# First layer: keys stored head by head, their rotation shared by three engines, the fifth convolution input and the step widths projected a block early; the first query weights loaded ahead of the tables

## The chip, the cores and the metric

The kernel runs on one core of one Trainium2 chip. The metric is the device time of one execution in microseconds, the median of three; the kernel before took 2115.05 us (2112.51 to 2116.24).

## The reference, cut to what matters

```
xn = _layernorm(x)                                  # 2048 tokens, width 256
# first layer: a state-space mixer
zxbcdt = einsum(xn, in_proj_w)                      # z 512, xBC 512 + 2*64, dt 4
xBC = silu(causal_depthwise_conv(xBC, conv_w) + conv_b)      # 4 taps
dt = softplus(dt + dt_bias)
y = ssd(x, dt, A, B, C, D_skip) * sigmoid(z)        # chunked scan, carries a state
s = rmsnorm_by_head(y) * norm_w @ o_proj_w
g = silu(quantised_ffn(xn))                         # gate, up, down; 704 hidden
x = x + s * g
xn = _layernorm(x)
# second layer: causal attention, 16 query heads, 4 key heads of 128
q, k = rope(xn @ Wq), rope(xn @ Wk)     # concat[x1*cos - x2*sin, x1*sin + x2*cos]
s = softmax(q k^T * scale) v @ Wo
g = silu(mixture_of_64_experts(xn))                 # top 4
x = x + s * g
```

## The kernel before

The 2048 tokens go through the first layer in four blocks of 512, one after the other. A block projects its normalised input on TensorE (convolution inputs x0 to x4, step widths dt, gates z, feed-forward gate/up), convolves on VectorE, scans in four chunks of 128, and ends with the second layer's keys and values, which are rotated, split into a rounded part and a rest, and stored to DRAM. The projections of a block's x0 to x3 are made ahead, at the end of the block before; x4 and dt come first in the block itself. Jobs on TensorE take eight PSUM banks in turn, so a job waits until the eighth before it has been read out. The convolution's sums lie in the same SBUF as the keys' parts, and the gates z in that of the last key parts and the values, so a block's convolution waits until the keys of the block before have reached DRAM. After the four blocks come the routing of the experts, the loads of the tables and query weights, and eight passes of attention with the experts between them.

Of the kernel before, what the change touches and what calls it, by code (L numbers as in the profile page):

```python
# [10 lines left out]
F32 = mybir.dt.float32  # L11
# [3 lines left out]
ALU = mybir.AluOpType  # L15
# [3 lines left out]
P = 128  # L19
# [72 lines left out]
def build(nc, a, scratch, out):  # L92
    ctx = ExitStack()
    with ctx:
# [68 lines left out]
        xdt, sq = (raw[:, 2 * j:2 * j + 2, TAPS - 1:].rearrange("p v (h i) -> p v h i", h=NH) for j in range(2))  # L163
        ksum = [raw[:, 4, TAPS - 1:], sw("ksum1", [P, BLK])[:]]
        bd = sw("bd", [P, 2, NH, NS])
# [12 lines left out]
        xn1b = wm[:].rearrange("p v h i -> p (v h i)").rearrange("p (k t) -> p k t", t=BLK)  # L178
        ku = sw("ku", [P, BLK])
        sdec = ku[0:NS, :].rearrange("p (h d) -> p h d", h=NH)  # L180

# [126 lines left out]
        next_var, next_root, next_scale = sem("next_var_ready"), sem("next_root_ready"), sem("next_scale_ready")  # L308
        scale_ready, head_ready = sem("scale_ready"), sem("first_head_ready")
        turned_kept, next_rest = sem("turned_input_kept"), sem("next_rest_ready")  # L310
        k_summed, k_hi = sem("k_summed"), sem("k_hi")
# [12 lines left out]
        xn1_ready, x1_ready, xn1_kept = sem("xn1_ready"), sem("x1_ready"), sem("xn1_kept")  # L324
        k_stored, v_stored, rows_stored, cleared = sem("keys_stored"), sem("values_stored"), sem("rows_stored"), sem("cleared")
        route_dve, route_exp, route_psum = sem("route_dve"), sem("route_exp_done"), sem("route_psum_ready")
# [36 lines left out]
        def taken_early(it):  # L363

            return [(it, f"xnT{k}", "act" if it else "dve") for k in range(KD)] + [(it, f"x{m}", "dve") for m in range(NH)]

        def block_jobs(it):
            jobs = [(f"x{NH}", "dve"), ("dt", "dve")]
            jobs += [(f"z{m}", "act") for m in range(NH)]
            for m in range(MH):  # L370
                jobs += [(f"gate{m}", "act")] if m < MH - 1 else []
                jobs += [(f"up{m}", "dve")]

            def before_scan(c):
                return [(f"seg{c}", "act"), (f"dec{c}", "act"), (f"score{c}", "dve"), (f"xtok{c}", "dve"), (f"btok{c}", "dve")]

            jobs += before_scan(0)
            for c in range(NC):
                jobs += before_scan(c + 1) if c + 1 < NC else []
                jobs += [(f"st{c}", "dve"), (f"y{c}", "dve"), (f"down{c}", "act")]  # L380
                jobs += [(f"ss{c - 1}", "dve")] if c else []
            jobs += [(f"ss{NC - 1}", "dve")]
            jobs += [(f"o{c}{j}", "dve") for pair in range(0, NC, 2) for j in range(2) for c in (pair, pair + 1)]
            rest = [(f"xn1T{k}", "act") for k in range(KD)]
            rest += [(f"k{h}", "dve") for h in range(KVH)] + [(f"v{c}", "dve") for c in range(NC)] + [("route", "dve")]
            return [(it, *job) for job in jobs] + (taken_early(it + 1) if it + 1 < NPASS else []) + [(it, *job) for job in rest]
# [131 lines left out]
        def _(sp):  # L518
# [30 lines left out]
            def during_block(it, following):  # L549
# [9 lines left out]
                sp.dma_start(scratch["xn1"][bass.ds(it * BLK, BLK), :].rearrange("(c p) d -> p c d", p=P), xn1[:]).then_inc(rows_stored, 16)  # L559
                sp.wait_ge(k_ready, (it + 1) * KVH)  # L560
                sp.sem_inc(sp_passed, 1)
                for t, n in ((khi, "khi"), (klo, "klo")):
                    sp.dma_start(scratch[n][:, :, bass.ds(it * BLK, BLK)].rearrange("h d t -> d h t"), t[:].bitcast(F32)).then_inc(k_stored, 16)
                if following < NPASS:
# [10 lines left out]
            sp.wait_ge(rows_stored, 32 * NPASS)  # L575
            sp.wait_ge(k_stored, 32 * NPASS)
            sp.wait_ge(v_stored, 32 * NPASS)
# [4 lines left out]
            meet(sp, MEET_R)  # L582

            sp.dma_start(cosq, a["cos"]).then_inc(tables_loaded, 16)
            sp.dma_start(sinq, a["sin"]).then_inc(tables_loaded, 16)

# [53 lines left out]

            load_wq(0)
            load_wo(0)
            for c in range(NPASS):
# [35 lines left out]
        def _(pe):  # L679
# [16 lines left out]
            def project_early(it):  # L696
# [8 lines left out]
                for m in range(NH):  # L705
                    b = bank(it, f"x{m}")
                    cols = slice(DIN + m * P, DIN + (m + 1) * P)
                    for k in range(KD):
# [4 lines left out]
                        last = nc.tensor.matmul(b[:, :], winh[:, k, cols], xnl[:, k, :], start=False, stop=(k == KD - 1))  # L713
                    last.then_inc(psum_ready, 1)

            pe.wait_ge(first_loaded, 16 * NFIRST)
# [4 lines left out]
            for it in range(NPASS):  # L721
# [20 lines left out]

                project_input(f"x{NH}", winh, winl, slice(DIN + NH * P, DIN + (NH + 1) * P), P)
                b = begin("dt")
                for c in range(NC):
                    for k in range(KD):
                        tok, dts = slice(c * P, (c + 1) * P), slice(2 * DIN + 2 * NS, NIN)
                        d = b[:, c * NH:(c + 1) * NH]
                        nc.tensor.matmul(d, xnh[:, k, tok], winh[:, k, dts], start=(k == 0), stop=False)
                        nc.tensor.matmul(d, xnh[:, k, tok], winl[:, k, dts], start=False, stop=False)  # L750
                        last = nc.tensor.matmul(d, xnl[:, k, tok], winh[:, k, dts], start=False, stop=(k == KD - 1))
                end(last)
                for m in range(NH):
# [357 lines left out]
        def _(act):  # L1111
# [37 lines left out]
            for it in range(NPASS):  # L1149
# [8 lines left out]
                nc.scalar.activation(spv[:, 2, :], spv[:, 2, :], ACT.Ln).then_inc(sp_act, 1)  # L1158

                if it:  # L1160
                    act.wait_ge(k_stored, 32 * it)
                    act.wait_ge(v_stored, 32 * it)
# [51 lines left out]
                for k in range(KD):  # L1214
                    take(f"xn1T{k}", xn1b[:, k, :], ACT.Copy)
                for h in range(KVH):
                    act.wait_ge(k_summed, it * KVH + h + 1)
                    nc.scalar.activation(khi[:, h, :], ksum[h % 2], ACT.Copy).then_inc(k_hi, 1)
                for c in range(NC):
                    filled(act, it, f"v{c}")  # L1220
# [155 lines left out]
        def _(pool):  # L1376
# [10 lines left out]
            for it in range(NPASS):  # L1387
# [22 lines left out]
                if it + 1 < NPASS:  # L1410
# [3 lines left out]
                    for k in range(KD):  # L1414
                        emptied(pool, it + 1, f"xnT{k}")
                        nc.gpsimd.tensor_tensor(xnl[:, k, :], xf[:, k, :], xnh[:, k, :].bitcast(F32), ALU.subtract).then_inc(next_rest, 1)
                emptied(pool, it, f"xn1T{KD - 1}")
                nc.gpsimd.tensor_copy(xn1T[:, :, bass.ds(it * BLK, BLK)], xn1b)
# [71 lines left out]
        def _(dve):  # L1490
# [69 lines left out]
            for it in range(NPASS):  # L1560
# [8 lines left out]
                def convolve(m):  # L1569

                    emptied(dve, it, f"x{m}")
                    link(V.tensor_scalar(acc[:, m, :], raw[:, m, TAPS - 1:], convw[:, m, TAPS - 1:TAPS], convb[:, m:m + 1], ALU.mult, ALU.add))
                    for k in range(TAPS - 2, -1, -1):
                        linked()
                        ins = V.scalar_tensor_tensor(acc[:, m, :], raw[:, m, k:k + BLK], convw[:, m, k:k + 1], acc[:, m, :], ALU.mult, ALU.add)
                        if k:
                            link(ins)
                        else:
                            ins.then_inc(conv_summed, 1)

                if it == 0:
                    for m in range(NH):
                        taps_input(0, m)
                if it:
                    dve.wait_ge(k_ready, it * KVH)
                taps_input(it, NH)

                if it:
                    dve.wait_ge(k_stored, 32 * it)
                convolve(0)  # L1590

                filled(dve, it, "dt")
                take(V.tensor_tensor(spv[:, 0, :].rearrange("p (c h) -> p c h", h=NH), bank(it, "dt")[:, 0:NC * NH].rearrange("p (c h) -> p c h", h=NH),
                                     dtb[:].unsqueeze(1).to_broadcast([P, NC, NH]), ALU.add))

# [29 lines left out]

                for m in range(1, EARLY):
                    convolve(m)
# [123 lines left out]
                if it + 1 < NPASS:  # L1751
                    for m in range(NH):
                        taps_input(it + 1, m)

                H2 = HD // 2

# [6 lines left out]
                for h in range(KVH):  # L1763
# [4 lines left out]
                    if h >= 2:  # L1768
                        dve.wait_ge(k_ready, it * KVH + h - 1)
                    V.tensor_tensor(ku[0:H2, :], b[H2:, :], sin[H2:, :], ALU.mult)  # L1770
                    V.tensor_tensor(ku[H2:, :], b[0:H2, :], sin[0:H2, :], ALU.mult)
                    take(V.tensor_tensor(ksum[h % 2], b[:, :], cos[:, :], ALU.mult))
                    emptied(dve, it, f"k{h}")
                    V.tensor_tensor(ksum[h % 2], ksum[h % 2], ku[:], ALU.add).then_inc(k_summed, 1)
                    if h:
# [322 lines left out]
```

## Time and profile before

| | us |
|---|---|
| median of three runs | 2115.05 |
| profiled execution, its own time | 2118.87 |
| its span | 2117.1 |
| first layer's blocks 30-140, 140-248, 248-357, 357-470: PE busy | 98.16, 100.71, 102.58, 92.84 |
| the same: DVE busy | 81.16, 76.05, 77.21, 74.75 |
| DVE in 0-640, L1572 waiting for the key store to land | 16.6 in 3 times |
| PE in 0-640, L857 waiting for DVE's normalised rows | 14.2 in 3 times |
| ACT busy on the whole span | 994.1 (47%) |
| POOL busy on the whole span | 728.3 (34%) |

How to read it: the engines are PE (TensorE), DVE (VectorE), ACT (ScalarE) and POOL (GpSimd), SPq is the queue that issues most transfers. The layer with the blocks ends near 470 us of the span, routing near 517 us, and the attention passes fill the rest. A wait row names the instruction that waited, what released it, and the time in all, the times and the longest.

### The profile page before, as it was taken

What the parts mean: (1) busy time and instruction counts of PE and PEld (TensorE: products, weight loads), DVE (VectorE), ACT (ScalarE), POOL (GpSimd) and SP (SyncE); (2) the same over time, 40 slices, a digit from 0 to 9 for tenths busy, and PEclk for the clock granted to TensorE, in tenths of its full rate; (3) what the DMA queues carried; (4) which work ended last, traced back from release to release, by engine and by line L of the source; (5) the groups of instructions that cost most, each with busy time, mean ns of one, the idle gap of its engine ahead of it and who ended that gap; (6) DMA issues with size and microseconds to landing.
All of it is one profiled execution on the core that took longest, in us unless ns stands there. A gap on an engine that the chain in (4) does not pass through costs nothing. (4 is left out here: it accounts for less than half of the span.)

```text
span 2117.1 us, 35079 instructions
## 1 busy us (share of the span) xinstructions
PE 1916.8 (91%) x12480; PEld 1686.1 (80%) x12480; DVE 1411.2 (67%) x3529; ACT 994.1 (47%) x2030; POOL 728.3 (34%) x705
## 2 busy tenths in 40 slices
PE   6989999951689999999999999999999999998898
PEld 4757776730579988998898899889888988997887
DVE  6676767667676656766675666667666756766676
ACT  3333333330245555555565555455555555555344
POOL 1312221201733333335324333342443233336764
PEclk9999999985799999999999999999999999999999
DMA  7430303023532221142112113411121151111231
GB/s 279 175 130 1 130 1 120 1 100 104 174 103 72 61 84 50 52 114 88 48 57 60 58 43 93 114 53 55 41 77 43 55 152 54 43 54 34 58 114 46
DMA packets 125371, 168.87 MB, mean 80 GB/s; under 512 B 14465, under 2 KB 94097, under 8 KB 124689
## 3 DMA queue, kind: packets, MB, share of 16 engines
q1 hardware_dynamic: 111936, 132.92, 20.3%
q0 software_dynamic: 12448, 33.59, 4.7%
q8 instruction: 101, 1.65, 0.3%
q14 instruction: 70, 0.57, 0.1%
q10 hardware_dynamic: 816, 0.14, 0.1%
HBM read 101.58 MB, written 65.01 MB: 79 GB/s over the span
## 5 line engine op out<-in xcount | busy, mean ns | idle before, releaser
L1936 DVE TENSOR_TENSOR ptl<-score_banks,pth 128x512 fp32r<-128x512 f32 (+3 forms) x432 | 257.8, 622 | 233.5 <-ACT pth L1274 233.2
L1256 ACT ACTIVATE prob<-prob,negmax 128x128 f32<-128x128 f32 (+15 forms) x256 | 307.7, 1202 | 121.8 <-DVE prob L1889 121.0
L979 PE MATMUL bank<-pth,vh 128*128 128x256 f32 x1088 | 314.4, 289 | 25.0 <-DVE ptl L1936 24.7
L979 PE MATMUL bank<-pth,vl 128*128 128x256 f32 x1088 | 309.3, 284 | 0.0
L979 PE MATMUL bank<-ptl,vh 128*128 128x256 f32 x1088 | 309.0, 284 | 0.0
L926 PE MATMUL score_banks<-kh,qh 128*128 128x512 f32 (+3 forms) x640 | 271.2, 424 | 21.0 <-DVE prob L1889 13.6
L1274 ACT ACTIVATE pth<-score_banks 128x512 fp32r<-128x512 f32 (+3 forms) x432 | 221.1, 544 | 126.7 <-PE score_banks L965 122.9
L1889 DVE TENSOR_SCALAR_CACHE_REDUCE prob<-score_banks,negmax 128x512 f32<-128x512 f32 (+3 forms) x384 | 248.9, 648 | 45.3 <-PE score_banks L928 13.1
L1460 POOL DMA_DIRECT2D scratch_slot_y<-ym x128 | 71.0, 555 | 545.1 <-ACT ym L1310 534.8
L979 PEld LDWEIGHTS bank<-pth,vh 128*128 128x128 f32 x1088 | 206.5, 190 | 36.5 <-issue 26.8
L926 PE MATMUL score_banks<-kh,ql 128*128 128x512 f32 (+3 forms) x640 | 234.4, 366 | 0.0
L926 PE MATMUL score_banks<-kl,qh 128*128 128x512 f32 (+3 forms) x640 | 234.3, 366 | 0.0
L1936 DVE TENSOR_TENSOR ptl<-bank,pth 128x512 fp32r<-128x512 f32 (+3 forms) x208 | 119.5, 574 | 170.4 <-ACT pth L1274 169.7
L965 PE MATMUL score_banks<-pack,prob 128*128 128x128 f32 x1520 | 218.5, 275 | 0.0
L979 PEld LDWEIGHTS bank<-ptl,vh 128*128 128x128 f32 x1088 | 206.3, 190 | 4.7
L979 PEld LDWEIGHTS bank<-pth,vl 128*128 128x128 f32 x1088 | 206.8, 190 | 0.0
L1889 DVE TENSOR_SCALAR_CACHE_REDUCE prob<-score_banks 128x512 f32<-128x512 f32 (+3 forms) x256 | 162.0, 633 | 63.0 <-PE score_banks L928 52.3
L965 PEld LDWEIGHTS score_banks<-pack,prob 128*128 128x128 f32 x1520 | 176.7, 141 | 7.9 <-issue 0.2
L495 POOL TENSOR_TENSOR qswap<-qraw,rope 64x512 f32<-64x512 f32 x58 | 74.5, 1284 | 312.7 <-ACT qraw L1241 304.6
L1274 ACT ACTIVATE pth<-bank 128x512 fp32r<-128x512 f32 (+3 forms) x208 | 105.0, 505 | 140.1 <-PE bank L965 137.7
L926 PEld LDWEIGHTS score_banks<-kh,qh 128*128 128x128 f32 x640 | 121.9, 190 | 44.8 <-DVE prob L1889 22.3
L1009 PE MATMUL bank<-xT,w1T 128*96 128x128 f32 x1024 | 135.2, 275 | 8.9 <-ACT xT L1298 8.9
(375 smaller groups left out, 4185.1 us busy)
## 6 DMA issues: line engine op xcount, KB each, us to landing
w1T<-in_L_ffn_gate_up_proj SPq DMA_DIRECT2D x128, 192.0 KB, 2.5
scratch_slot_x<-zero SPq DMA_DIRECT2D x64, 256.0 KB, 2.3
xr<-scratch_slot_x SPq DMA_DIRECT2D x128, 128.0 KB, 3.1
scratch_slot_y<-ym POOLq DMA_DIRECT2D x128, 128.0 KB, 2.9
w2T<-in_L_ffn_down_proj SPq DMA_DIRECT2D x128, 96.0 KB, 2.5
scratch_khi<-khi SPq DMA_DIRECT2D x4, 1024.0 KB, 4.4
scratch_klo<-klo SPq DMA_DIRECT2D x4, 1024.0 KB, 7.8
scratch_vhi<-vhi SPq DMA_DIRECT2D x4, 1024.0 KB, 8.4
```

Source lines behind the costliest of these rows:

```text
L495: ops.tensor_tensor(qswap[0:H2, :], qraw[H2:, :], sinq[H2:, tok], ALU.mult).then_inc(q_chain, 1)
L926: last = nc.tensor.matmul(bk, part[:, i, t // 4 % 2, q], k[:, keys], start=(x == 0), stop=(g < t // 4 and x == 2), skip_group_check=True)
L965: last = nc.tensor.transpose(bk[:, x * P:(x + 1) * P], prob[:, w % 2, b * P:(b + 1) * P], ident)
L979: last = nc.tensor.matmul(ps[OB][:, 0:HPP * P], v[:, b, :], pt[:, b].rearrange("p i q -> p (i q)"), start=(b == 0 and x == 0), stop=(b == ...
L1009: last = nc.tensor.matmul(ps[MB][0:EI, g * P:(g + 1) * P], w1T[:, n % RAW, k, g, :], xT[:, k, :], start=(k == 0), stop=(k == KD - 1))
L1256: nc.scalar.activation(row, row, ACT.Exp, bias=negmax[:, w % 2:w % 2 + 1], scale=-1.0, accum_out=rowsum[:, t % 4, i:i + 1]).then_inc(p_rea ...
L1274: nc.scalar.activation(pth[:, 4 * g:4 * g + n, i, :], turn_bank(w, g)[:, 0:n * P].rearrange("p (b q) -> p b q", q=P), ACT.Copy).then_inc(p ...
L1460: pool.dma_start(scratch["slot_y"][bass.ds(n * P, P), :], ym[:, n % 2, :]).then_inc(moe_stored[n % 2], 16)
L1889: V.tensor_scalar(prob[:, w % 2, g * BLK:g * BLK + part.shape[1]], part, -1.0, m if g else None, ALU.mult, ALU.min, accum_out=m).then_inc( ...
L1936: V.tensor_tensor(ptl[:, at, i, :], turn_bank(w, g)[:, 0:n * P].rearrange("p (b q) -> p b q", q=P), pth[:, at, i, :].bitcast(F32), ALU.sub ...
```

## The change

Keys are stored by head: each head's rounded part and rest get a transfer and a semaphore of the head's own. ACT waits for that of a head before it makes the convolution's first product (the newest tap and the bias) of the channel group that lies there; DVE makes the other three taps. The swapped halves of a key head are copied out of PSUM by ACT, multiplied with the sine table by POOL, and DVE subtracts them. The fifth convolution input and dt of a block are projected and read out at the end of the block before, ahead of the turning of the rows for the keys, and DVE makes the step widths before any convolution. The summed keys lie in the feed-forward's output buffer. In the second layer, the load of the first query weights is issued before those of the cosine and sine tables.

```diff
-        ksum = [raw[:, 4, TAPS - 1:], sw("ksum1", [P, BLK])[:]]
+        ksum = [gg[:].rearrange("p c d -> p (c d)")[:, j * BLK:(j + 1) * BLK] for j in range(2)]
...
+        kswap = [ku, sw("ku1", [P, BLK])]
...
-            return ... + [(it, f"x{m}", "dve") for m in range(NH)]
+            return ... + [(it, f"x{m}", "dve") for m in range(NCV)] + [(it, "dt", "dve")]
...
 SyncE
-                sp.wait_ge(k_ready, (it + 1) * KVH)
-                sp.sem_inc(sp_passed, 1)
-                for t, n in ((khi, "khi"), (klo, "klo")):
-                    sp.dma_start(scratch[n][:, :, bass.ds(it * BLK, BLK)].rearrange("h d t -> d h t"), t[:].bitcast(F32)).then_inc(k_stored, 16)
+                for h in range(KVH):
+                    for t, n, done in ((khi, "khi", k_hi), (klo, "klo", k_ready)):
+                        sp.wait_ge(done, it * KVH + h + 1)
+                        sp.sem_inc(sp_passed, 1)
+                        sp.dma_start(scratch[n][h, :, it * BLK:(it + 1) * BLK], t[:, h, :].bitcast(F32)).then_inc(k_stored[h], 16)
...
-            sp.dma_start(cosq, a["cos"]).then_inc(tables_loaded, 16)
-            sp.dma_start(sinq, a["sin"]).then_inc(tables_loaded, 16)
...
             load_wq(0)
+            sp.dma_start(cosq, a["cos"]).then_inc(tables_loaded, 16)
+            sp.dma_start(sinq, a["sin"]).then_inc(tables_loaded, 16)
...
 TensorE: the projections of x4 and dt, unchanged in their products, go from the
 start of a block to the end of project_early of the block before
...
 ScalarE, start of a block
+                for m in range(NCV):
+                    emptied(act, it, f"x{m}")
+                    if it and m < KVH:
+                        act.wait_ge(k_stored[m], 32 * it)
+                    nc.scalar.activation(acc[:, m, :], raw[:, m, TAPS - 1:], ACT.Identity, scale=convw[:, m, TAPS - 1:TAPS], bias=convb[:, m:m + 1]).then_inc(conv_begun, 1)
+
                 if it:
-                    act.wait_ge(k_stored, 32 * it)
                     act.wait_ge(v_stored, 32 * it)
 ScalarE, keys
-                for h in range(KVH):
+                def swap_key(h):
+                    filled(act, it, f"k{h}")
+                    if h >= 2:
+                        act.wait_ge(k_summed, it * KVH + h - 1)
+                    b, H2 = bank(it, f"k{h}"), HD // 2
+                    nc.scalar.activation(kswap[h % 2][0:H2, :], b[H2:, :], ACT.Copy).then_inc(k_swapped, 1)
+                    nc.scalar.activation(kswap[h % 2][H2:, :], b[0:H2, :], ACT.Copy).then_inc(k_swapped, 1)
+                def key_hi(h):
                     act.wait_ge(k_summed, it * KVH + h + 1)
                     nc.scalar.activation(khi[:, h, :], ksum[h % 2], ACT.Copy).then_inc(k_hi, 1)
+                for h in range(KVH):
+                    swap_key(h)
+                    if h:
+                        key_hi(h - 1)
+                key_hi(KVH - 1)
...
 GpSimd, ahead of its copy of the turned rows
+                pool.wait_ge(rope_loaded, (it + 1) * 32)
+                for h in range(KVH):
+                    pool.wait_ge(k_swapped, (it * KVH + h + 1) * 2)
+                    nc.gpsimd.tensor_tensor(kswap[h % 2][:], kswap[h % 2][:], sin[:], ALU.mult).then_inc(k_turned, 1)
...
 VectorE, convolution
-                    link(V.tensor_scalar(acc[:, m, :], raw[:, m, TAPS - 1:], convw[:, m, TAPS - 1:TAPS], convb[:, m:m + 1], ALU.mult, ALU.add))
+                    dve.wait_ge(conv_begun, it * NCV + m + 1)
...
-                taps_input(it, NH)
-                if it:
-                    dve.wait_ge(k_stored, 32 * it)
-                convolve(0)
 (reading out x4 and dt goes to the end of the block before, behind x0 to x3)
...
-                for m in range(1, EARLY):
+                for m in range(EARLY):
                     convolve(m)
 VectorE, keys
-                    V.tensor_tensor(ku[0:H2, :], b[H2:, :], sin[H2:, :], ALU.mult)
-                    V.tensor_tensor(ku[H2:, :], b[0:H2, :], sin[0:H2, :], ALU.mult)
+                    dve.wait_ge(k_swapped, (it * KVH + h + 1) * 2)
                     take(V.tensor_tensor(ksum[h % 2], b[:, :], cos[:, :], ALU.mult))
                     emptied(dve, it, f"k{h}")
-                    V.tensor_tensor(ksum[h % 2], ksum[h % 2], ku[:], ALU.add).then_inc(k_summed, 1)
+                    dve.wait_ge(k_turned, it * KVH + h + 1)
+                    V.tensor_tensor(ksum[h % 2], ksum[h % 2], kswap[h % 2][:], ALU.subtract).then_inc(k_summed, 1)
```

## Rows read from the trace of the kernel before

**Rows 1.** Waits of PE, second block, 138.5 to 247.8: total us, times, longest.

```profile
PE bank L732 <- ACT zs L1152: 3.5, 1, 3.5
PE bank L792 <- ACT xc L1183: 0.9, 1, 0.9
PE score_banks L732 <- DVE hT L1644: 0.8, 1, 0.8
```

**Rows 2.** Timeline around the second block's end: start, duration, engine, line, work, idle before.

```profile
230.91 0.69 DVE L1770 TENSOR_TENSOR ku<-score_banks,sin 64x512 f32<-64x512 f32 x1 [1.65 <-PE score_banks L740]
...
244.36 0.48 PE L732 MATMUL score_banks<-xnh,winh 128*128 128x512 f32 x1
...
247.47 0.41 DVE L1784 COPY lg<-score_banks 128x256 f32<-128x256 f32 x1
...
253.82 0.55 DVE L1572 TENSOR_SCALAR acc<-raw,convw,convb 128x512 f32<-128x512 f32 x1 [5.34 <-DMA scratch_klo<-klo]
```

**Rows 3.** Timeline of ACT at the second layer's start.

```profile
526.62 0.63 ACT L1232 ACTIVATE wqh<-wq 128x512 fp32r<-128x512 f32 x1 [5.06 <-DMA wq<-in_L_attn_Wq]
```

More of the change, by code:

```diff
@@ L309, in build @@
         scale_ready, head_ready = sem("scale_ready"), sem("first_head_ready")
+        conv_begun = sem("conv_begun")
+        k_stored = [sem(f"key_stored{h}") for h in range(KVH)]
+        k_swapped, k_turned = sem("k_swapped"), sem("k_turned")
         turned_kept, next_rest = sem("turned_input_kept"), sem("next_rest_ready")
@@ L324, in build @@
         xn1_ready, x1_ready, xn1_kept = sem("xn1_ready"), sem("x1_ready"), sem("xn1_kept")
-        k_stored, v_stored, rows_stored, cleared = sem("keys_stored"), sem("values_stored"), sem("rows_stored"), sem("cleared")
+        v_stored, rows_stored, cleared = sem("values_stored"), sem("rows_stored"), sem("cleared")
         route_dve, route_exp, route_psum = sem("route_dve"), sem("route_exp_done"), sem("route_psum_ready")
@@ L363, in taken_early @@
         def taken_early(it):
-            return [(it, f"xnT{k}", "act" if it else "dve") for k in range(KD)] + [(it, f"x{m}", "dve") for m in range(NH)]
+            return [(it, f"xnT{k}", "act" if it else "dve") for k in range(KD)] + [(it, f"x{m}", "dve") for m in range(NCV)] + [(it, "dt", "dve")]
         def block_jobs(it):
-            jobs = [(f"x{NH}", "dve"), ("dt", "dve")]
-            jobs += [(f"z{m}", "act") for m in range(NH)]
+            jobs = [(f"z{m}", "act") for m in range(NH)]
             for m in range(MH):
@@ L575, in _ @@
             sp.wait_ge(rows_stored, 32 * NPASS)
-            sp.wait_ge(k_stored, 32 * NPASS)
+            for h in range(KVH):
+                sp.wait_ge(k_stored[h], 32 * NPASS)
             sp.wait_ge(v_stored, 32 * NPASS)
@@ L714, in project_early @@
                     last.then_inc(psum_ready, 1)
+                b = begin_at(it, f"x{NH}")
+                cols = slice(DIN + NH * P, DIN + (NH + 1) * P)
+                for k in range(KD):
+                    nc.tensor.matmul(b[:, :], winh[:, k, cols], xnh[:, k, :], start=(k == 0), stop=False)
+                    nc.tensor.matmul(b[:, :], winl[:, k, cols], xnh[:, k, :], start=False, stop=False)
+                    last = nc.tensor.matmul(b[:, :], winh[:, k, cols], xnl[:, k, :], start=False, stop=(k == KD - 1))
+                last.then_inc(psum_ready, 1)
+                b = begin_at(it, "dt")
+                for c in range(NC):
+                    for k in range(KD):
+                        tok, dts = slice(c * P, (c + 1) * P), slice(2 * DIN + 2 * NS, NIN)
+                        d = b[:, c * NH:(c + 1) * NH]
+                        nc.tensor.matmul(d, xnh[:, k, tok], winh[:, k, dts], start=(k == 0), stop=False)
+                        nc.tensor.matmul(d, xnh[:, k, tok], winl[:, k, dts], start=False, stop=False)
+                        last = nc.tensor.matmul(d, xnl[:, k, tok], winh[:, k, dts], start=False, stop=(k == KD - 1))
+                last.then_inc(psum_ready, 1)
             pe.wait_ge(first_loaded, 16 * NFIRST)
@@ L741, in project @@
                     end(last)
[L743 to L752, printed above, removed]
                 for m in range(NH):
@@ L1416, in _ @@
                         nc.gpsimd.tensor_tensor(xnl[:, k, :], xf[:, k, :], xnh[:, k, :].bitcast(F32), ALU.subtract).then_inc(next_rest, 1)
+                pool.wait_ge(rope_loaded, (it + 1) * 32)
+                for h in range(KVH):
+                    pool.wait_ge(k_swapped, (it * KVH + h + 1) * 2)
+                    nc.gpsimd.tensor_tensor(kswap[h % 2][:], kswap[h % 2][:], sin[:], ALU.mult).then_inc(k_turned, 1)
                 emptied(pool, it, f"xn1T{KD - 1}")
@@ L1571, in convolve @@
                     emptied(dve, it, f"x{m}")
-                    link(V.tensor_scalar(acc[:, m, :], raw[:, m, TAPS - 1:], convw[:, m, TAPS - 1:TAPS], convb[:, m:m + 1], ALU.mult, ALU.add))
+                    dve.wait_ge(conv_begun, it * NCV + m + 1)
                     for k in range(TAPS - 2, -1, -1):
-                        linked()
+                        if k < TAPS - 2:
+                            linked()
                         ins = V.scalar_tensor_tensor(acc[:, m, :], raw[:, m, k:k + BLK], convw[:, m, k:k + 1], acc[:, m, :], ALU.mult, ALU.add)
@@ L1579, in convolve, with inputs @@
                             ins.then_inc(conv_summed, 1)
-                if it == 0:
-                    for m in range(NH):
-                        taps_input(0, m)
-                if it:
-                    dve.wait_ge(k_ready, it * KVH)
-                taps_input(it, NH)
-                if it:
-                    dve.wait_ge(k_stored, 32 * it)
-                convolve(0)
-                filled(dve, it, "dt")
-                take(V.tensor_tensor(spv[:, 0, :].rearrange("p (c h) -> p c h", h=NH), bank(it, "dt")[:, 0:NC * NH].rearrange("p (c h) -> p c h", h=NH),
-                                     dtb[:].unsqueeze(1).to_broadcast([P, NC, NH]), ALU.add))
+                def inputs(it):
+                    for m in range(NCV):
+                        taps_input(it, m)
+                    filled(dve, it, "dt")
+                    take(V.tensor_tensor(spv[:, 0, :].rearrange("p (c h) -> p c h", h=NH), bank(it, "dt")[:, 0:NC * NH].rearrange("p (c h) -> p c h", h=NH),
+                                         dtb[:].unsqueeze(1).to_broadcast([P, NC, NH]), ALU.add))
+                if it == 0:
+                    inputs(0)
                 emptied(dve, it, "dt")
@@ L1751, in _ @@
                 if it + 1 < NPASS:
-                    for m in range(NH):
-                        taps_input(it + 1, m)
-                H2 = HD // 2
+                    inputs(it + 1)
                 def key_rest(h):
```

## The prediction

> The change acts on the first layer's four blocks, up to 470 us. There TensorE sets the pace: in the second block it is busy 100.71 of 108 us, and it waits for little [rows 1]. VectorE has far more idle time, so its savings count only where they end a wait of TensorE.
>
> VectorE gains much. Its two half-width products per key head, 0.69 us each [rows 2], go: 5.5 us a block. The wait for the key store, 5.34 us [rows 2] and 16.6 us over three boundaries, leaves its queue, and five first taps of 0.55 us [rows 2] go to ScalarE. The step widths, which came behind that wait and a convolution, come about 8 us earlier, and with them ScalarE's reading of the gates, whose lateness costs TensorE 3.5 us a block; the waits for the convolved inputs and the hidden rows add 0.9 and 0.8 us [rows 1]. ScalarE must still wait for the value stores, so I count 4.5 us of these 5.2 or so a boundary: 13.5 us over three.
>
> Projecting x4 and the step widths early adds no TensorE work; it moves about 4 us, the stretch that begins at 244.36 us [rows 2], ahead of the turning of the rows, where TensorE waited 14.2 us in three boundaries. The 3 us waits of two of those are partly filled by it: 1 us more. At the last block's end VectorE, not TensorE, finishes the keys; it gains about 2.5 us there. The query weights waited 5.06 us behind the tables [rows 3], but the same products also need the tables, which now land last: 0.5 us. The sum is 17.5 us, so 2097.5 us.
>
> It could end slower if the keys, now passed from ScalarE to GpSimd to VectorE and started 4 us later, delayed the value stores and so the gates by some 3 us at each boundary: 2124 us.
>
> I predict 2097.5 us, 2087 to 2109; faster by over 0.2% 0.84, within 0.2% 0.10, slower 0.06.

## The result

The changed kernel takes 2088.2 us (2086.99 to 2090.2), the kernel before 2113.78 us in the same session: a ratio of 0.9879, 95% interval 0.9862 to 0.9897, or 25.6 us less. The two traced executions lie 31.8 us apart (spans of 2117.1 and 2085.3 us), because the one of before, at 2118.87 us, was 5 us above its kernel's median and the one of the changed kernel 1 us below. So the traces say where the time went, and the medians how much of it counts.

The page of the changed kernel, busy time and share of the span by engine:

```profile
span 2085.3 us, 35208 instructions
...
PE 1908.1 (92%) x12480; PEld 1681.0 (81%) x12480; DVE 1383.5 (66%) x3477; ACT 1026.4 (49%) x2082; POOL 753.0 (36%) x721
```

VectorE is busy 27.7 us less, ScalarE 32.3 us more (994.1 before), GpSimd 24.7 us more (728.3 before). TensorE does the same 12480 products and is busy 8.7 us less. The first query product of the second layer starts at 530.68 us before and at 497.81 us after; the 32.9 us between them are more than the whole difference, so the attention passes gave nothing. From that product to the end of the span the traces of the kernel before, of the changed kernel and of the six variants below last 1582.0 to 1587.5 us, whatever the variant: a difference of a few us between two runs need not come from the layer that was changed.

Inside the first layer one stretch of each block carries most of it: from the first product of the gates z (in the kernel before the one behind the step widths) to the first product of the chunk sums, with which the scan begins. Windows over that stretch at the second, third and fourth block, kernel before; the columns are the busy us (and instructions) of each engine, TensorE's granted clock, the DMA share and GB/s:

```profile
139.70:167.99 28.29, 23.22 (x93) 17.72 (x92) 20.05 (x46) 9.88 (x16) 2.72 (x2) 0.94 0.39 137
248.75:276.00 27.25, 25.32 (x91) 20.14 (x92) 20.62 (x45) 10.52 (x17) 2.72 (x2) 0.82 0.39 139
358.26:385.08 26.82, 22.83 (x93) 17.97 (x92) 20.65 (x46) 10.54 (x17) 2.72 (x2) 0.94 0.40 144
```

The same windows of the changed kernel:

```profile
132.37:152.98 20.61, 20.61 (x93) 16.98 (x92) 19.20 (x43) 15.46 (x24) 2.93 (x2) 1.00 0.43 148
231.88:253.32 21.44, 20.91 (x93) 16.91 (x92) 19.66 (x44) 15.95 (x24) 2.93 (x2) 1.00 0.49 146
334.10:354.72 20.62, 20.62 (x93) 16.98 (x92) 19.29 (x43) 15.48 (x23) 2.93 (x2) 1.00 0.43 150
```

82.36 us have become 62.67, 19.7 us less. TensorE's idle time there (length less busy) fell from 10.99 to 0.53 us, and its busy time for the same products from 71.37 to 62.14 us, as the granted clock went from 0.94, 0.82 and 0.94 to 1.00. So nearly half of this gain is busy time, not waits, and most of that is clock: an estimate from these rows, length times the part of the clock that was missing, comes to 8.2 us before and to nothing after. In the first block, where no store has to land, the stretch fell from 28.24 to 25.09 us; TensorE was busy 21.66 us in both at a granted clock of 1.00, so there the gain is all waits. Another 6.5 us came ahead of the stretch: from the turning of the next block's input, with which a block's end begins, to the gates' first product the three boundaries lasted 96.72 us before and 90.18 us after.

What answers [rows 1], TensorE's waits of the changed kernel in its second block, 130 to 233 us (total, times, longest): the waits for the gates and the hidden rows are gone (in the block behind it 0.5 us is left for the gates).

```profile
PE score_banks L760 <- ACT wm L1162: 0.7, 1, 0.7
PE score_banks L707 <- ACT xnh L1142: 0.3, 1, 0.3
PE bank L802 <- ACT xc L1198: 0.3, 1, 0.3
```

What answers [rows 2], the timeline around the end of the changed kernel's second block:

```profile
219.70 0.69 DVE L1800 TENSOR_TENSOR gg<-score_banks,cos 128x512 f32<-128x512 f32 x1 [4.55 <-ACT ku L1238]
...
231.88 0.48 PE L752 MATMUL bank<-xnh,winh 128*128 128x512 f32 x1
...
233.21 0.41 DVE L1813 COPY lg<-score_banks 128x256 f32<-128x256 f32 x1
...
238.01 10.36 DVE L1611 SCALAR_TENSOR_TENSOR acc<-raw,convw,acc 128x512 f32<-128x512 f32 x12
...
243.02 2.07 ACT L1162 ACTIVATE zs<-bank 128x512 f32<-128x512 f32 x4 [2.49 <-DMA scratch_vlo<-vlo]
```

VectorE's convolutions follow 4.8 us behind the start of its last work of the block (lg), with the step widths done in between and no wait for the store; before, they began 6.35 us behind it and the step widths came only after the first one. ScalarE now waits 2.49 us for the value store ahead of the gates. Before, it read the gates at 261.46 us, 14.0 us behind lg; now it does so 9.8 us behind it:

```profile
261.46 2.07 ACT L1152 ACTIVATE zs<-bank 128x512 f32<-128x512 f32 x4
```

What answers [rows 3], the start of the second layer: the rounding of the query weights no longer waits, the tables do.

```profile
490.49 0.61 ACT L1263 ACTIVATE wqh<-wq 128x512 fp32r<-128x512 f32 x1
495.08 1.23 DVE L1900 TENSOR_SCALAR rope<-rope 128x2048 f32<-128x2048 f32 x1 [2.00 <-DMA rope<-in_sin]
```

### The profile page after: what moved, and what is told of

The parts are those of the page before. It is cut to its first block and busy times, and to the rows that moved or that the text cites. A ratio compares the mean times of both kernels' runs of the same rounds, so it can differ in the third digit from the quotient of the medians.

```text
span 2085.3 us, 35208 instructions
## 1 busy us (share of the span) xinstructions
PE 1908.1 (92%) x12480; PEld 1681.0 (81%) x12480; DVE 1383.5 (66%) x3477; ACT 1026.4 (49%) x2082; POOL 753.0 (36%) x721
```

## The experiments

Three theories were set against each other. Place: the earlier projection and reading of x4 and the step widths is what pays. Relief: what pays is that VectorE gives work to ScalarE and GpSimd and no longer waits for the key store. Stores: what pays is that keys are stored head by head.

### The early place alone

Against the kernel before, with the products and the reading of x4 and dt moved as in the change and the key sums in the output buffer:

```diff
-            return [(it, f"xnT{k}", "act" if it else "dve") for k in range(KD)] + [(it, f"x{m}", "dve") for m in range(NH)]
+            return [(it, f"xnT{k}", "act" if it else "dve") for k in range(KD)] + [(it, f"x{m}", "dve") for m in range(NCV)] + [(it, "dt", "dve")]
...
+                if it:
+                    dve.wait_ge(k_stored, 32 * it)
-                for m in range(1, EARLY):
+                for m in range(EARLY):
                     convolve(m)
```

> The kernel before, with one part of the change: x4 and the step widths are projected and read out at the end of the block before, VectorE makes the step widths ahead of every convolution, and the key sums lie in the output buffer so that this can be done. Keys are rotated and stored whole as before, all taps stay with VectorE, the tables load first. Theory of place: the earlier place of x4 and the step widths fills TensorE's waits for the rows (6.5 us of the two traces' 31.8) and lets ScalarE read the gates in time, so this part alone gives at least 14 of the 25.6 us: 2100 us or less, and the stretch from the gates' first product to the chunk sums' first product, 26.8 to 28.3 us before and 20.6 to 21.4 after, falls to 24 or less. Theory of VectorE's relief: the convolutions still begin only when the last key has landed, so TensorE goes on waiting there; the stretch stays above 25 us and only the filled waits are gained: 2105 to 2108 us.

Measured: 2114.32 us, ratio 1.0008 (0.9999 to 1.0018): nothing gained. Both forecasts missed, that of relief (2105 to 2108 us) too, as it had TensorE's waits for the gates stay as they were. TensorE's waits from 110 to 470 us:

```profile
PE bank L747 <- ACT zs L1157: 13.5, 2, 6.9
PE bank L862 <- DVE xn L1522: 8.0, 1, 8.0
PE score_banks L747 <- ACT zs L1157: 6.6, 1, 6.6
```

The two 3 us waits for the rows are filled, as the place theory says (what is left, 8.0, is the last block's). In exchange TensorE waits 6.6 to 6.9 us at each boundary for the gates, and the stretch grows to 30.3 to 30.5 us. The timeline of the third block shows why (TensorE's first gate product is at 244.62):

```profile
245.50 0.37 SPq L562 DMA_DIRECT2D scratch_khi<-khi  x1
...
250.22 1.48 SPq L568 DMA_DIRECT2D scratch_vlo<-vlo  x1
...
260.82 1.28 ACT L1157 ACT_TABLE_LOAD   x1 [10.62 <-issue]
262.11 2.06 ACT L1157 ACTIVATE zs<-bank 128x512 f32<-128x512 f32 x4
262.76 0.80 PE L747 MATMUL bank<-xnh,wguh 128*128 128x512 f32 x1 [6.89 <-ACT zs L1157]
```

The DMA view of this run gives the last value store 10.5 us to landing: 250.22 + 10.5 = 260.7, and there ScalarE goes on. The gates are read 17.5 us behind TensorE's first gate product. TensorE can run on for eight banks, some 11 us (48 products, 0.23 us apart), and then stands. TensorE asks for the gates 4.1 us sooner than in the kernel before (244.62 for 248.75 us), and the last value store leaves at the same time (250.22 for 250.34 us). The place theory falls.

### All but the early place

Against the changed kernel, with the products and the reading of x4 and dt moved back to their block's start:

```diff
-            jobs = [(f"z{m}", "act") for m in range(NH)]
+            jobs = [(f"x{NH}", "dve"), ("dt", "dve")]
+            jobs += [(f"z{m}", "act") for m in range(NH)]
```

> The changed kernel with x4 and the step widths projected and read out at the start of their own block, as before; keys by head, rotation on three engines, first taps on ScalarE and the query weights first stay. Theory of place: the filled waits and most of the gain in the stretch from the gates to the chunk sums are lost: 2102 us or more. Theory of VectorE's relief: the convolutions still begin early and carry less, so only the filled waits are lost: 2093 to 2096 us, with that stretch, x4 and step widths left out, at 22 us or less.

Measured: 2089.09 us, ratio 0.9893 (0.9876 to 0.9911): 0.9 us above the changed kernel's median, and the intervals of the two overlap. So the medians show no loss; the place theory's 2102 us is far off, and relief's 2093 to 2096 us, with 5 to 8 us lost, missed too. The traces show more: the two waits of 3 us for the rows are back (14.0 us in three waits, 8.0 in one with the change), and the first query product starts at 503.01 us, 5.2 us later than with the change, of which the attention passes of this trace make up 3.8. What the early place is worth beside the rest lies between nothing and some 5 us, and these runs do not say where.

### VectorE's relief alone

Against the kernel before: copies by ScalarE, turning by GpSimd, first taps and the wait for the store on ScalarE, the step widths ahead of every convolution, the key sums in the output buffer. x4 and dt stay in their own block, with one whole key store and the tables first.

```diff
+                for m in range(NCV):
+                    emptied(act, it, f"x{m}")
+                    if it and m == 0:
+                        act.wait_ge(k_stored[0], 32 * it)
+                    nc.scalar.activation(acc[:, m, :], raw[:, m, TAPS - 1:], ACT.Identity, scale=convw[:, m, TAPS - 1:TAPS], bias=convb[:, m:m + 1]).then_inc(conv_begun, 1)
...
+                    swap_key(h)
...
+                    nc.gpsimd.tensor_tensor(kswap[h % 2][:], kswap[h % 2][:], sin[:], ALU.mult).then_inc(k_turned, 1)
...
-                convolve(0)
                 filled(dve, it, "dt")
...
-                for m in range(1, EARLY):
+                for m in range(EARLY):
                     convolve(m)
```

> The kernel before with VectorE's relief alone: the swapped halves of the keys copied by ScalarE and turned by GpSimd, the first taps made by ScalarE, which also does the waiting for the key store, and the step widths made ahead of every convolution. x4 and the step widths are projected in their own block, keys are stored whole and the tables load first, as before. Theory of VectorE's relief: nearly the whole gain stands, 2089 us of the run without the early place and some 2 us for the tables: 2090 to 2094. Theory of the stores: without stores by head the convolutions begin late and the gates are read late, so at least 8 us of it go: 2098 or more.

Measured: 2090.07 us, ratio 0.9892 (0.9871 to 0.9914), 24.2 us under the kernel before of the same session (2114.26). The windows of the stretch:

```profile
133.60:155.68 22.08, 22.08 (x92) 18.06 (x92) 19.49 (x42) 15.99 (x25) 2.94 (x2) 0.93 0.41 143
235.11:257.28 22.17, 22.17 (x92) 18.11 (x92) 19.38 (x42) 16.35 (x25) 2.93 (x2) 0.92 0.42 145
339.11:359.79 20.68, 20.68 (x93) 16.92 (x93) 18.70 (x41) 15.22 (x24) 3.00 (x2) 1.00 0.45 156
```

Length and busy time are equal: TensorE does not wait at all, though here the whole store is waited for:

```profile
235.91 0.22 ACT L1160 ACTIVATE spv<-spv 128x16 f32<-128x16 f32 x1 [3.31 <-DVE spv L1622]
...
238.26 3.65 ACT L1168 ACTIVATE acc<-raw,convb,convw 128x512 f32<-128x512 f32 x5 [0.60 <-DMA scratch_klo<-klo]
...
246.06 2.07 ACT L1156 ACTIVATE zs<-bank 128x512 f32<-128x512 f32 x4 [2.86 <-DMA scratch_vlo<-vlo]
```

The step widths' chain covers all but 0.60 us of the key store, and the gates are read 10.95 us behind their first product, inside the eight banks. The relief alone makes 24.2 us where the whole change made 25.6, and the stores theory falls for this placing of the work. In the traces it brings the first query product from 530.68 to 504.44 us, 26.2 of the 32.9 us.

### Whole key stores in the changed kernel

Against the changed kernel; ScalarE waits once, ahead of its first tap, for the whole store:

```diff
-                for h in range(KVH):
-                    for t, n, done in ((khi, "khi", k_hi), (klo, "klo", k_ready)):
-                        sp.wait_ge(done, it * KVH + h + 1)
...
+                sp.wait_ge(k_ready, (it + 1) * KVH)
...
+                for t, n in ((khi, "khi"), (klo, "klo")):
+                    sp.dma_start(scratch[n][:, :, bass.ds(it * BLK, BLK)].rearrange("h d t -> d h t"), t[:].bitcast(F32)).then_inc(k_stored[0], 16)
```

> The changed kernel with the keys of a block stored whole, once the last head is split, and one wait of ScalarE for that store ahead of the first tap; all else as changed. Theory of the stores: the convolutions, and the value stores that queue behind the keys', come some 4 us later, TensorE waits for the gates at each of three boundaries, and 10 us or more are lost: 2098 or more. Theory of VectorE's relief: what counts is the work and the order on VectorE; the store's landing is covered by the step widths' chain, and the time stays within 4 us of the changed kernel's: 2092 or less.

Measured: 2105.24 us, ratio 0.9954 (0.9939 to 0.9969): 17.0 us lost. Here the stores theory is right and the relief theory, with 2092 us or less, wrong. Waits from 110 to 470 us, and the third block's timeline (first gate product at 241.93):

```profile
ACT acc L1172 <- DMA scratch_klo<-klo: 9.9, 3, 3.3
PE bank L750 <- ACT zs L1160: 7.9, 2, 4.4
...
PE score_banks L750 <- ACT zs L1160: 3.5, 1, 3.5
```

```profile
241.83 0.37 SPq L566 DMA_DIRECT2D scratch_khi<-khi  x1
...
249.86 3.65 ACT L1172 ACTIVATE acc<-raw,convb,convw 128x512 f32<-128x512 f32 x5 [3.33 <-DMA scratch_klo<-klo]
...
256.99 2.06 ACT L1160 ACTIVATE zs<-bank 128x512 f32<-128x512 f32 x4 [2.18 <-DMA scratch_vlo<-vlo]
```

With x4 and dt out of the way, the first gate product comes at the same time as the first key store, where with the relief alone it comes 5 us behind it (235.11 and 230.16), and the gates are read 15.06 us after it: TensorE stands 3.5 to 4.4 us at each boundary, and the stretch is 26.07 to 28.02 us long at a granted clock of 0.87 to 0.93. In the changed kernel the first head's store leaves at 222.52 us, 9.4 us ahead of the first gate product, and the gates are read 11.1 us behind it. So the early place makes TensorE ask for the gates sooner, and the stores by head bring them sooner. Together with the order of the tables they put the changed kernel 1.9 us ahead of the relief alone by the medians, whose intervals overlap, and 6.6 us by the traces' first query products.

### The first taps back on VectorE

Against the changed kernel; ScalarE's first products are left out, and VectorE waits for each head's store:

```diff
-                    dve.wait_ge(conv_begun, it * NCV + m + 1)
+                    if it and m < KVH:
+                        dve.wait_ge(k_stored[m], 32 * it)
+                    link(V.tensor_scalar(acc[:, m, :], raw[:, m, TAPS - 1:], convw[:, m, TAPS - 1:TAPS], convb[:, m:m + 1], ALU.mult, ALU.add))
```

> The changed kernel with the first tap of each convolution back on VectorE (five products of 0.55 us a block more, which wait for each head's store themselves). Theory of place: within 3 us of 2088. Theory of VectorE's relief: the hidden rows and the convolved inputs come 2 to 3 us late in each of four blocks, so 2094 or more.

Measured: 2099.72 us, ratio 0.9938 (0.9915 to 0.9961): 11.5 us lost. The stretch in all four blocks:

```profile
28.59:56.52 27.93, 23.85 (x92) 19.16 (x93) 23.61 (x50) 10.73 (x17) 5.34 (x4) 0.89 0.91 335
137.64:160.64 23.00, 21.41 (x92) 16.63 (x91) 21.50 (x48) 11.42 (x18) 2.72 (x2) 1.00 0.38 135
240.19:264.69 24.50, 22.45 (x92) 18.07 (x92) 22.87 (x49) 12.92 (x20) 2.72 (x2) 0.93 0.43 128
344.72:368.48 23.76, 21.36 (x92) 16.64 (x92) 22.26 (x49) 12.18 (x20) 2.72 (x2) 1.00 0.40 142
```

It is 2.84, 2.39, 3.06 and 3.14 us longer than in the changed kernel (25.09, 20.61, 21.44, 20.62), 11.4 us in all, as much as the medians differ (the two traced executions lie 14.4 us apart). Five products of 0.54 us, 2.7 us a block, went on TensorE's path about one for one.

### The keys rotated by VectorE alone

Against the changed kernel; ScalarE's copies and GpSimd's products are left out:

```diff
-                    dve.wait_ge(k_swapped, (it * KVH + h + 1) * 2)
+                    V.tensor_tensor(ku[0:H2, :], b[H2:, :], sin[H2:, :], ALU.mult)
+                    V.tensor_tensor(ku[H2:, :], b[0:H2, :], sin[0:H2, :], ALU.mult)
...
-                    V.tensor_tensor(ksum[h % 2], ksum[h % 2], kswap[h % 2][:], ALU.subtract).then_inc(k_summed, 1)
+                    V.tensor_tensor(ksum[h % 2], ksum[h % 2], ku[:], ALU.add).then_inc(k_summed, 1)
```

> The changed kernel with the keys rotated by VectorE alone, as before (two half-width products more for each head, no copies by ScalarE and no products by GpSimd). Theory of place: TensorE has no wait left there that this touches, and the time stays within 4 us of 2088: 2092 at most. Theory of VectorE's relief: VectorE's end of a block comes 3 to 5 us later at each of three boundaries, the convolutions and the value stores with it, and 6 us or more are lost: 2094 or more.

Measured: 2094.52 us, ratio 0.9908 (0.9892 to 0.9925): 6.3 us lost by the medians, the relief's side of the line by a little; the interval just overlaps that of the changed kernel (0.9862 to 0.9897). The stretch lasts 21.93, 24.59 and 21.87 us at the three boundaries, 5.7 us more than in the changed kernel, in a traced execution that was the slowest of the four (2100.71 us).

## Why the prediction was right in its direction and short in its size

The forecast was 2097.5 us, 17.5 us less than before; the kernel takes 2088.2 us, 25.6 us less. The time lies inside the range given, near its fast end.

The main cause is VectorE's relief. A kernel that had only this part of the change (swapped key halves copied by ScalarE and turned by GpSimd, first taps and the wait for the key store on ScalarE, step widths made ahead of every convolution) took 2090.07 us against 2114.26 us: 24.2 us. Taking parts out of the changed kernel points the same way: with the first taps back on VectorE it took 11.5 us more, with the keys rotated by VectorE alone 6.3 us more (an interval that just overlaps). Without the early place of x4 and the step widths it took 0.9 us more, which is within the spread of the runs.

- That TensorE sets the pace, and that savings of VectorE count only where they end a wait of TensorE: this held. VectorE was busy 61.32 of the 82.36 us between the gates' first product and the chunk sums at three boundaries, and it was still what TensorE waited for, through the feed-forward's hidden rows and ScalarE's reading of the gates. The first block shows it plainest: with VectorE busy 3.0 us less, the stretch got 3.15 us shorter at an unchanged clock.
- The forecast counted 4.5 us a boundary, 13.5 us in all, from TensorE's waits. This is the term that was mis-sized. The stretch from the gates to the chunk sums fell by 7.68, 5.81 and 6.20 us, 19.7 us in the two traces. Waits account for 10.5 us, less than forecast, because the one boundary that was read is the worst: TensorE waited 5.07 us there and 1.93 and 3.99 us at the next two, where the gates cost nothing and 1.85 us. The other 9.2 us are busy time, for which the forecast had no term; the granted clock in that stretch rose from 0.94, 0.82 and 0.94 to 1.00. Three of the four falls of the clock in it came right behind a wait of 1.9 to 3.5 us, so a wait and the slow products behind it were counted as a wait alone. The two errors partly cancel, and that part is luck.
- The first block was left out of the forecast. Its convolutions wait for no store, but its first taps were on VectorE too: the stretch fell from 28.24 to 25.09 us, and with the taps back on VectorE it was 27.93.
- That the wait for the key store, 5.34 us in the second block, would leave VectorE's queue: this held, and it needs no stores by head. In the kernel with the relief alone the keys are still stored whole; ScalarE waited for them 2.1 us over three boundaries, and TensorE did not wait in the stretch. There the wait lies in ScalarE's queue, behind the step widths' chain, which covers most of it.
- The early place of x4 and the step widths, projected at the end of the block before, was to bring 1 us: alone it gained nothing (2114.32 us, ratio 1.0008, 0.9999 to 1.0018). With the rest it is worth 0.9 us by the medians, not clear of their spread, and 5.2 us by the traces' first query products; the size stays open. The two waits of 3 us for the normalised rows were filled (of the 14.2 us that the forecast read there, 8.0 are the last block's, behind which no block comes), but TensorE then asked for the gates 4.1 us sooner and the value store left no sooner, as the keys come behind the moved products. That is the adverse path the forecast named, and it is real: with the early place and whole key stores the changed kernel took 2105.24 us, 17.0 us more. The stores by head pay for it.
- The last block's end was to bring 2.5 us. From its routing products to the routing's last cast the traces show 56.3 us before and 55.6 us after: 0.7 us.
- The query weights ahead of the tables were to bring 0.5 us. From the routing's last cast to the first query product the traces show 13.33 us before and 11.43 us after: 1.9 us. The tables do land last, as was said, but VectorE's wait for them is 2.00 us.

What stays open is how the 24.2 us split between rotation, taps and the new order on VectorE when the early place is left out: they were taken away one by one only with it. Open too is how much the early place, the stores by head and the query weights add to it together, 1.4 to 1.9 us by the medians and 6.6 us by the traces.

## What to carry to other kernels

An engine that is busy two thirds of the time can still be in series with the bound engine in one stretch; work moved off it there comes back one for one (five first taps of 0.54 us were worth 2.4 to 3.1 us a block), and the bound engine's clock may give nearly as much again as its waits (8.2 and 10.5 us here). Read the waits at every boundary before multiplying: the one read here was the worst of three. Ahead of pulling a projection forward, ask what its engine will need next and how soon: TensorE could run 11 us ahead on eight banks, and an early job that made it ask before the stores had landed gained nothing where the keys were stored whole. When a wait cannot go, put it behind other work on an engine with time: a whole key store cost VectorE 16.6 us of waiting over three boundaries and ScalarE, with the relief alone, 2.1.

## What the runs showed of the hardware

VectorE's subtraction of two SBUF operands can be held up while a GpSimd product runs. Timeline of the changed kernel in the keys of the second block:

```profile
223.61 0.68 DVE L1789 TENSOR_TENSOR klo<-gg,khi 128x512 fp32r<-128x512 f32 x1
223.74 1.68 POOL L1451 TENSOR_TENSOR ku<-ku,sin 128x512 f32<-128x512 f32 x1 [0.85 <-ACT ku L1238]
224.49 0.69 DVE L1800 TENSOR_TENSOR gg<-bank,cos 128x512 f32<-128x512 f32 x1 [0.20 <-DVE klo L1789]
...
225.66 1.68 POOL L1451 TENSOR_TENSOR ku<-ku,sin 128x512 f32<-128x512 f32 x1 [0.24 <-ACT ku L1238]
226.13 1.76 DVE L1789 TENSOR_TENSOR klo<-gg,khi 128x512 fp32r<-128x512 f32 x1
```

The same subtraction takes 0.68 us at 223.61, begun ahead of GpSimd's product, and 1.76 us at 226.13, begun inside one; it ends 0.55 us behind that product's end (227.34). The product by the cosines at 224.49, whose other operand is in PSUM, is not held up. So the rotation's new shape costs VectorE about 1 us at such a place, out of the 5.5 us a block that it saves. The Trainium skill, "SBUF — State Buffer", section "SBUF: two separate sides", says that GpSimd and a VectorE operation with two SBUF inputs take one shared pair of ports in turn, whoever starts first holding it for the whole instruction; the trace agrees, by these three durations.

In the stretch from the gates to the chunk sums TensorE's clock fell three times behind a wait, and once with no wait ahead. Behind the 3.46 us wait at the first boundary the products, 0.23 us apart at first, are 0.43 us apart from 156.24 us on:

```profile
154.61 0.50 PE L732 MATMUL bank<-xnh,wguh 128*128 128x512 f32 x1 [3.46 <-ACT zs L1152]
...
156.67 0.63 PE L733 MATMUL bank<-xnl,wguh 128*128 128x512 f32 x1
```

With no wait ahead it fell at the next boundary. In the kernel before, the second block's step widths (24 products, 4 columns wide, from 245.83 us) run 0.11 us apart and then 0.21 us, and the gates behind them 0.43 us apart; from 255.13 us on they are 0.23 us apart again:

```profile
247.87 0.25 PE L750 MATMUL score_banks<-winl,xnh 128*128 128x4 f32 x1
...
248.32 0.35 PE L750 MATMUL score_banks<-winl,xnh 128*128 128x4 f32 x1
...
249.32 0.63 PE L733 MATMUL bank<-xnl,winh 128*128 128x512 f32 x1
...
255.36 0.39 PE L733 MATMUL bank<-xnl,winh 128*128 128x512 f32 x1
```

That is the lower of the two levels, 1.2 for 2.4 GHz, for about 7 us. In the changed kernel the clock falls behind the same products too, only the gates no longer stand there. They run from 210.47 us; eight turning products and a wait of 0.74 us follow, and then the first four products of the keys are 0.82 us apart, the next twelve 0.43 us:

```profile
214.89 3.43 PE L760 MATMUL score_banks<-wm,wk 128*128 128x512 f32 x4 [0.74 <-ACT wm L1162]
218.16 5.31 PE L760 MATMUL bank<-wm,wk 128*128 128x512 f32 x12
```

The granted clock is 0.90 to 0.91 from the keys' first product to the gates at all three boundaries of the changed kernel, where it was 0.92, 0.98 and 0.93 before: some 1.4 us of what the gates gained in clock the keys pay, estimated from these windows as before. Over the three blocks, from 105.39 to 442.35 us before and from 102.32 to 412.11 us after, TensorE is still busy 9.6 us less (306.56 and 296.96 us). The Trainium skill, "TensorE: Matmul & The Clock Gate", section "What's actually happening", says that the gate follows how busy the array has lately been and that activity releases it; the early place alone agrees (waits of 6.6 to 6.9 us, a granted clock of 0.83 in the stretch). Behind the step widths the fall is not regular: in the kernel before the stretches behind the first and the third boundary's step widths begin at the full level. No run here shows what decides it.
